# Positions padded to 80 rows and loaded third, their products ahead of the embedding's, fewer idle products, and the first statistics moved up

## The chip, the cores and the metric

The kernel runs on all 8 cores of one Trainium2 chip. Each core works on its own 8 of the 64 images and there is no exchange between cores. The metric is the device time in microseconds of the slowest core, as the median of several runs; lower is better.

A core has five engines that run side by side, each in its own order: TensorE (PE; its weight loads, PEld, overlap its products), VectorE (DVE), ScalarE (ACT), GpSimd (POOL) and SyncE (SP), which here issues nearly all transfers. Transfers run on 16 DMA engines. Engines wait for each other on semaphores only.

## The reference

One layer of a small vision tower. Images of 3 x 96 x 96 are cut into 36 patches of 768 numbers; a class token and the patches give 37 tokens of 256 numbers for each image:

```python
proj = einsum('bnf,df->bnd', patches, W) + b
h = concatenate([cls, proj], axis=1) + pos_enc          # 37 tokens of 256
h = h + attn(layernorm(h))    # layernorm again, token shift mixed with mk, mv, mr, K V R products,
                              # a scan S = S * decay + K over the tokens, (S * first + K) * V * sigmoid(R), Wo
h = h + ffn(layernorm(h))     # gate and up 256 -> 704, silu(gate) * up, down 704 -> 256
```

In `ffn`, weights and activations are first rounded to a 4-bit grid in blocks of 16 (scale = largest magnitude / 6).

## The kernel before

The 8 x 37 = 296 tokens of a core are cut into three tiles of 111, 121 and 64 tokens. Tiles 0 to 2 go through the embedding, the first normalisation, the token mixing in two groups (tile 0; tiles 1 and 2), the output mixing, the second normalisation, quantisation and the feed-forward products. At the same time the weights of the feed-forward stage are quantised: gate and up together in four parts (units 0 to 3), down in two (units 4 and 5). The order on each engine is written out by hand as a list of calls, and it isn't changed at run time.

**Loads.** SP issues them in this order: gate/up part 0, part 1, patches of tile 0, first half of the embedding weights, positions, second half, gate/up part 2, patches of tile 1, down weights, patches of tile 2, mixing weights, gate/up part 3. All but the positions are 128 partitions high. The positions are a table of 74 rows of 256 numbers: 37 rows of position encodings and 37 rows with the class token and the bias.

**The embedding on PE.** `embed(j)` (L1033) first multiplies a selection matrix with the positions (L1041), which places position, class token and bias in the bank of PSUM, and then adds six products of patches and weights (L1047). A float32 product leaves two records in the trace. Ahead of it PE multiplies the identity by itself (L1027, `keep_busy`): 8 times in `warm`, then 11 and 10 times, 29 in all.

**DVE at the start.** For a unit of weights DVE takes block maximum (L703), scale (L710), inverse (L716), scaled value (L722), then, around a step on ACT (L509), round (L743) and back (L749); a scaling (L326) ends it, on DVE for unit 0 and on POOL for unit 1. Behind `back_fused(1)` come `block_max(2)` and then, mixed with the further steps of unit 2, the statistics of the first embedded tile: `embed_stats` (L765), `embed_mean` (L771), `embed_variances` (L778). POOL makes small factors of them (`ln1_small`, L332), which ACT needs to write the normalised tile z (L446), which PE transposes (L1056). Then come ACT's and DVE's mixing (L475, L789), the projections (L1068), the scan (L799) and the output mixing (L1079, L1083), whose statistics are taken at L834.

Of the kernel before, what the change touches and what calls it, by code (L numbers as in the profile page):

```python
# [27 lines left out]
T = NP * NP + 1  # L28
C = 256
# [12 lines left out]
FIRST = [0, 111, 232]  # L42
COUNT = [111, 121, 64]
# [49 lines left out]
WARM = 8  # L93

SELECTED = 2 * T
SELECT_IMAGES = 4

STAT_BANK = 4
# [12 lines left out]
def bank_of(*job):  # L111

    return next((bank, jobs.index(job)) for bank, jobs in BANK_JOBS.items() if job in jobs)
# [24 lines left out]
def build(nc, patches, w_embed, vectors, w_mix, positions, w_gate_up, w_down, out):  # L138
# [3 lines left out]
    with ctx:  # L142
        def sb(name, shape, dt=F32):
            return ctx.enter_context(nc.sbuf_tensor(name, shape, dt))
# [4 lines left out]

        ident = sb("ident", [P, P])  # L150
        minus = sb("minus", [P, P], F32R)
        pos = sb("pos", [SELECTED, C])
        select = sb("select", [SELECTED, SELECT_IMAGES * T])
        vec = sb("vec", [P, 7, KC])
        one_minus = sb("one_minus", [P, 3, KC])
# [64 lines left out]
        full = [sem(f"bank_full{i}") for i in range(8)]  # L220
# [44 lines left out]
        @block.sync  # L265
        def _(sp):
            def load_part(i):
                i0, i1 = W_PARTS[i]
                sp.dma_start(gu_nat[:, i0:i1, :], w_gate_up[:, i0:i1, :]).then_inc(s_gu[i], 16)

            def load_patches(j):
                cols = slice(FC * FIRST[j], FC * (FIRST[j] + COUNT[j]))
                sp.dma_start(patch_t[:, cols], patches[:, cols]).then_inc(s_x[j], 16)

            def load_embed(i):
                half = slice(i * FC // 2, (i + 1) * FC // 2)
                sp.dma_start(w_t[:, half, :], w_embed[:, half, :]).then_inc(s_w[i], 16)

            def load_positions():
                sp.dma_start(pos[:, :], positions).then_inc(s_par, 16)  # L280

            def load_mixing():
                sp.dma_start(att_t[:, :, :, :], w_mix).then_inc(s_att, 16)

            def load_down():
                sp.dma_start(dn_nat[:, :, :], w_down).then_inc(s_dn, 16)

            load_part(0)
            load_part(1)
            load_patches(0)  # L290
            load_embed(0)
            load_positions()
            load_embed(1)
            load_part(2)
            load_patches(1)
            load_down()
            load_patches(2)
            load_mixing()
            load_part(3)
            for j in range(TILES):  # L300
                bank, used = bank_of("dn", j)
                sp.wait_ge(free[bank], used + 1)
                if j == LAST:
                    sp.dma_start(out_v[FIRST[j]:, 0:P], res[0:HALF, j, 0:P]).then_inc(s_out, 16)
                else:
                    for r0, r1 in STORES[j]:
                        sp.dma_start(out_v[FIRST[j] + r0:FIRST[j] + r1, :], res[r0:r1, j, :]).then_inc(s_out, 16)
            sp.wait_ge(s_out, 16 * (sum(len(rows) for rows in STORES[:LAST]) + KC))
# [380 lines left out]
        def _(dve):  # L689


            def block_max(u):
                n = rows_of[u]
                if u < len(W_PARTS):
                    dve.wait_ge(s_gu[u], 16)
                elif u < WU:
                    dve.wait_ge(s_dn, 16)
                elif u < WU + TILES:
                    dve.wait_ge(s_u2, u - WU + 1)
                else:  # L700
                    bank, used = bank_of("gu", *H_UNITS[u - WU - TILES])
                    dve.wait_ge(free[bank], used + 1)
                nc.vector.tensor_reduce(q_max[u][0:n, :], blocks(value[u]), AX.X, ALU.max,  # L703
                                        apply_absolute_value=True).then_inc(s_q[u], 1)

            def block_scale(u):

                n = rows_of[u]
                dve.wait_ge(s_q[u], MAX)
                nc.vector.tensor_scalar(q_scale[u][0:n, :], q_max[u][0:n, :], 1.0 / 6.0, 1e-12,  # L710
                                        ALU.mult, ALU.max).then_inc(s_q[u], 1)
# [55 lines left out]
            def embed_mean(j):  # L767
                n = COUNT[j]
                dve.wait_ge(s_bn1[j], 1)
                nc.vector.memset(mark[:, :], 0.0)  # L770
                nc.vector.bn_aggr(mv1[0:n, j, :], stats1[0:n, j, :]).then_inc(s_bn1[j], 1)  # L771

            def embed_variances(j):

                n = COUNT[j]
                dve.wait_ge(s_const, CONSTANTS)
                dve.wait_ge(s_bn1[j], 2)
                nc.vector.scalar_tensor_tensor(var1[0:n, j, :], cst[0:n, 4:6], mv1[0:n, j, 1:2], cst[0:n, 6:8],  # L778
                                               ALU.mult, ALU.add).then_inc(s_bn1[j], 1)
# [95 lines left out]
            round_fused(1)  # L875
            dequant(0)
            back_fused(1)
            block_max(2)
            embed_stats(0)
            embed_mean(0)  # L880
            block_scale(2)
            embed_variances(0)
            block_inverse(2)
            scaled(2)
            block_max(4)
# [127 lines left out]
        def _(pe):  # L1013
            def take(*job):

                bank, used = bank_of(*job)
                if used:
                    pe.wait_ge(free[bank], used)
                return banks[bank], full[bank]

            def keep_busy(times, *job):

                bank, used = bank_of(*job)
                if used:
                    pe.wait_ge(free[bank], used)
                for _ in range(times):
                    nc.tensor.matmul(banks[bank][:, 0:P], ident[:, :], ident[:, :], start=True, stop=True)  # L1027

            def warm():
                pe.wait_ge(s_const, CONSTANTS)  # L1030
                keep_busy(WARM, "em", 2)

            def embed(j):  # L1033

                n = COUNT[j]
                ps, done = take("em", j)
                if j == 0:
                    pe.wait_ge(s_select, 1)
                    pe.wait_ge(s_par, 16)
                at = FIRST[j] % T  # L1040
                nc.tensor.matmul(ps[0:n, 0:C], select[:, at:at + n], pos[:, :], start=True, stop=False)  # L1041
                pe.wait_ge(s_x[j], 16)
                for c in range(FC):
                    if j == 0 and c % (FC // 2) == 0:
                        pe.wait_ge(s_w[2 * c // FC], 16)
                    at = FC * FIRST[j] + c * n
                    last = nc.tensor.matmul(ps[0:n, 0:C], patch_t[:, at:at + n], w_t[:, c, :],  # L1047
                                            start=False, stop=(c == FC - 1))
                last.then_inc(done, 1)
# [172 lines left out]
                last.then_inc(done, 1)  # L1222

            warm()
            keep_busy(11, "em", 2)
            keep_busy(10, "k", 0)
            embed(0)
            turn_weights(0)
            embed(1)
# [62 lines left out]
def _layout(inputs):  # L1292

    import numpy as np

    def on_contraction(w):
        return w.T.reshape(-1, P, w.shape[0]).transpose(1, 0, 2)

    x = inputs["x"].reshape(IMAGES, CH, NP, PATCH, NP, PATCH).transpose(1, 3, 5, 0, 2, 4)
    x = x.reshape(FC, P, IMAGES, NP * NP)  # L1300
    patches = np.zeros((P, FC, IMAGES, T), x.dtype)
    patches[:, :, :, 1:] = x.transpose(1, 0, 2, 3)
    patches = patches.reshape(P, FC, CORES, TOK)
    own = [np.concatenate([patches[:, :, c, FIRST[j]:FIRST[j] + COUNT[j]].reshape(P, -1) for j in range(TILES)], axis=1)
           for c in range(CORES)]
    att = [inputs["L0_attn_" + n] for n in ("time_mix_k", "time_mix_v", "time_mix_r", "ln_w", "ln_b",
                                            "time_decay", "time_first", "Wk", "Wv", "Wr", "Wo")]
    gate, up = inputs["L0_ffn_w_gate"], inputs["L0_ffn_w_up"]
    gate_up = np.concatenate([gate, up])
    bias = np.broadcast_to(inputs["L0_tok_b"], (T - 1, C))  # L1310
    add = np.concatenate([inputs["L0_tok_cls_token"][0], bias])
    shared = {
        "w_embed": on_contraction(inputs["L0_tok_W"]),
        "vectors": np.stack([v.reshape(KC, P) for v in att[:7]]).transpose(2, 0, 1),
        "w_mix": np.stack([on_contraction(w) for w in att[7:]], axis=1),
        "positions": np.concatenate([inputs["L0_tok_pos_enc"][0], add]),
        "w_gate_up": gate_up.reshape(NU, P, C).transpose(1, 0, 2),
        "w_down": inputs["L0_ffn_w_down"].reshape(KC, P, INNER).transpose(1, 0, 2),
    }
    shared = {name: np.ascontiguousarray(a) for name, a in shared.items()}  # L1320
    return [{"patches": np.ascontiguousarray(p), **shared} for p in own]
# [16 lines left out]
```

## Time and profile before

| what | before |
|---|---|
| runs, median (lowest to highest) | 67.79 us (67.73 to 67.93) |
| profiled execution, span of the slowest core | 65.6 us |
| spans of the eight cores | 65.1 to 65.6 us |
| PE busy | 59.1 us, 90% |
| DVE busy | 53.6 us, 82% |
| ACT busy | 42.4 us, 65% |
| POOL busy | 31.7 us, 48% |
| loads and stores | 5.38 MB |

The span runs from the first to the last instruction of a core; for the profiled execution it is the time that is given, and a run's time contains what lies around it as well. The profile names engines, lines and tiles; busy shares are means over stages with different limits, and PE's contains the idle products.

### The profile page before, as it was taken

To read this page: it belongs to the slowest core of one execution; us is meant where nothing else is said; L and a number is where in the kernel's file an instruction comes from. 1 tells how busy PE (TensorE), PEld (TensorE's weight loads), DVE (VectorE), ACT (ScalarE), POOL (GpSimd) and SP (SyncE) were. 2 spreads that over 40 slices of the span, in tenths; PEclk is the share of its full clock that TensorE was granted. 3 is DMA by queue.
4 is the path that set the end of the run, shared out by engine and by line. 5 is a ranking of instruction groups with operands and counts; after the bars stand their busy time and mean duration, and the time that the engine had idled before them with its cause. 6 is when DMAs were issued, how large, how long until landed. Compare 5 with 4: busy or idle time off the path is not lost. (4 is left out here: it accounts for less than half of the span.)

```text
span 65.6 us, 1195 instructions; the slowest of 8 cores (65.1 to 65.6 us)
## 1 busy us (share of the span) xinstructions
PE 59.1 (90%) x355; PEld 48.2 (73%) x355; DVE 53.6 (82%) x161; ACT 42.4 (65%) x108; POOL 31.7 (48%) x65
## 2 busy tenths in 40 slices
PE   0799999999999999969979987999999999999920
PEld 0799999878866798859956465789787266888800
DVE  0039899999989999999899997999989899997210
ACT  0761774007879969999999879974734867463100
POOL 5500000019518379817999797159697925700000
PEclk9999999999999999999999999999999999999999
DMA  0598999999951000000000000000000000000221
GB/s 0 178 189 222 298 290 298 327 316 315 347 225 46 0 0 5 0 5 0 5 0 0 0 0 0 10 0 0 0 0 0 0 0 0 0 10 5 69 76 40
DMA packets 2259, 5.38 MB, mean 82 GB/s; under 512 B 410, under 2 KB 972, under 8 KB 2124
## 3 DMA queue, kind: packets, MB, share of 16 engines
q1 hardware_dynamic: 2028, 5.25, 26.9%
q10 hardware_dynamic: 224, 0.04, 0.4%
q8 instruction: 3, 0.05, 0.3%
q14 instruction: 4, 0.03, 0.2%
HBM read 4.99 MB, written 0.30 MB: 81 GB/s over the span
## 5 line engine op out<-in xcount | busy, mean ns | idle before, releaser
L1027 PE MATMUL bank<-ident 128*128 128x128 f32 x74 | 12.2, 335 | 2.4 <-POOL cst L341 2.0
L1027 PEld LDWEIGHTS bank<-ident 128*128 128x128 f32 x74 | 11.7, 247 | 2.7 <-POOL cst L341 2.0
L326 POOL TENSOR_TENSOR gu_nat<-gu_nat,q_scale 128x768 f32<-128x768 f32 (+1 forms) x3 | 4.0, 1349 | 12.0 <-DVE gu_nat L749 11.9
L1047 PE MATMUL bank<-w_t,patch_t 128*111 128x256 f32 (+2 forms) x36 | 8.3, 379 | 0.0
L1128 PE MATMUL bank<-gu_t,x_dqt 128*111 128x512 f32 (+3 forms) x36 | 8.2, 380 | 0.0
L1068 PE MATMUL bank<-mixed,att_t 128*128 128x111 f32 (+1 forms) x48 | 7.0, 299 | 0.5 <-issue 0.5
L703 DVE TENSOR_REDUCE bank<-gu_nat 128x48 f32<-128x768 f32 (+1 forms) x4 | 3.5, 885 | 4.6 <-DMA gu_nat<-in_w_gate_up 4.6
L1128 PEld LDWEIGHTS bank<-gu_t,x_dqt 128*111 128x111 f32 (+1 forms) x36 | 6.2, 178 | 1.4
L1047 PEld LDWEIGHTS bank<-w_t,patch_t 128*111 128x111 f32 (+2 forms) x36 | 6.0, 165 | 1.8
L1068 PEld LDWEIGHTS bank<-mixed,att_t 128*128 128x128 f32 x48 | 6.6, 191 | 0.7 <-issue 0.7
L561 ACT ACTIVATE gu_full<-bank 128x384 f32<-128x384 f32 (+1 forms) x8 | 3.4, 468 | 4.1 <-PE bank L1198 4.1
L1182 PE MATMUL bank<-dn_t,h_dqt 128*111 128x256 f32 (+3 forms) x24 | 5.9, 382 | 0.0
L716 DVE RECIPROCAL bank<-q_scale 128x48 f32<-128x48 f32 (+9 forms) x17 | 5.2, 308 | 0.2
L509 ACT ACTIVATE q_abs<-gu_nat 128x768 bf16<-128x768 f32 (+1 forms) x4 | 3.1, 787 | 3.2 <-DVE gu_nat L722 3.2
L326 POOL TENSOR_TENSOR hid<-hid,q_scale 111x256 f32<-111x256 f32 (+3 forms) x6 | 3.6, 620 | 2.6 <-DVE hid L749 2.5
L1182 PEld LDWEIGHTS bank<-dn_t,h_dqt 128*111 128x111 f32 (+3 forms) x24 | 4.0, 179 | 0.9 <-ACT h_dqt L546 0.3
L546 ACT ACTIVATE h_dqt<-bank 128x222 f32<-128x222 f32 (+5 forms) x8 | 2.7, 353 | 2.9 <-PE bank L1157 2.9
L332 POOL TENSOR_TENSOR ln<-mv,cst 111x1 f32<-111x1 f32 (+2 forms) x6 | 2.1, 345 | 5.3 <-DVE mv L771 3.2
L536 ACT ACTIVATE silu<-bank 111x256 f32<-111x256 f32 (+5 forms) x8 | 2.8, 351 | 2.4 <-PE bank L1128 2.1
L475 ACT ACTIVATE mixed<-xt,vec 128x111 f32<-128x111 f32 (+1 forms) x12 | 3.9, 420 | 0.0
L789 DVE SCALAR_TENSOR_TENSOR mixed<-xt,one_minus,mixed 128x108 f32<-128x108 f32 (+1 forms) x12 | 3.7, 355 | 0.0
L722 DVE SCALAR_TENSOR_TENSOR gu_nat<-gu_nat,bank 128x768 f32<-128x768 f32 (+1 forms) x4 | 3.5, 881 | 0.1
(103 smaller groups left out, 139.5 us busy)
## 6 DMA issues: line engine op xcount, KB each, us to landing
gu_nat<-in_w_gate_up SPq DMA_DIRECT2D x3, 384.0 KB, 6.1
att_t<-in_w_mix SPq DMA_DIRECT2D x1, 1024.0 KB, 14.6
w_t<-in_w_embed SPq DMA_DIRECT2D x2, 384.0 KB, 8.8
dn_nat<-in_w_down SPq DMA_DIRECT2D x1, 704.0 KB, 12.7
patch_t<-in_patches SPq DMA_DIRECT2D x1, 363.0 KB, 10.9
patch_t<-in_patches SPq DMA_DIRECT2D x1, 333.0 KB, 7.3
gu_nat<-in_w_gate_up SPq DMA_DIRECT2D x1, 256.0 KB, 14.5
patch_t<-in_patches SPq DMA_DIRECT2D x1, 192.0 KB, 12.6
```

Source lines behind the costliest of these rows:

```text
L326: engine.tensor_tensor(blocks(v), blocks(v), q_scale[u][0:n, :].unsqueeze(2).broadcast_to([n, nb, BLK]), ALU.mult).then_inc(s_q[u], 1)
L475: nc.scalar.activation(mixed[:, m, k, lo:hi], xt[:, k, lo:hi], ACT.Copy, scale=vec[:, m, k:k + 1]).then_inc(s_mix, 1)
L561: nc.scalar.activation(gu_full[:, k, lo:hi], banks[bank][:, 0:hi - lo], ACT.Copy).then_inc(s_full, 1)
L703: nc.vector.tensor_reduce(q_max[u][0:n, :], blocks(value[u]), AX.X, ALU.max, apply_absolute_value=True).then_inc(s_q[u], 1)
L716: nc.vector.reciprocal(q_inv[u][0:n, :], q_scale[u][0:n, :]).then_inc(s_q[u], 1)
L722: nc.vector.scalar_tensor_tensor(v, v, -BELOW_ONE, q_inv[u][0:n, :].unsqueeze(2).broadcast_to([n, nb, BLK]), ALU.mult, ALU.mult).then_inc( ...
L789: nc.vector.scalar_tensor_tensor(own, prev, one_minus[:, m, k:k + 1], own, ALU.mult, ALU.add).then_inc(s_mixed, 1)
L1027: nc.tensor.matmul(banks[bank][:, 0:P], ident[:, :], ident[:, :], start=True, stop=True)
L1047: last = nc.tensor.matmul(ps[0:n, 0:C], patch_t[:, at:at + n], w_t[:, c, :], start=False, stop=(c == FC - 1))
L1068: last = nc.tensor.matmul(ps[:, d * w:(d + 1) * w], att_t[:, m, k, d * P:(d + 1) * P], mixed[:, m, k, lo:hi], start=(k == 0), stop=(k == K ...
L1128: last = nc.tensor.matmul(both(ps[0:n, 0:2 * cn]), x_dqt[a][:, j, k, 0:n], both(gu_t[w][:, k, :])[:, :, c0:c0 + cn], start=(a == w == k == ...
L1182: last = nc.tensor.matmul(ps[0:n, 0:C], h_dqt[0:rows, j, at, t0:t0 + n], dn_t[0:rows, c, :], start=begin, stop=end)
```

## The change

The positions get six rows of zeros (80 rows) and are loaded third, ahead of the first patches. The three products with the positions become calls of their own (`place`), all three ahead of the first embedding; `embed` then only adds to what they left in the banks. The products still read 74 rows. The idle products go from 8 + 11 + 10 to 8 + 6. On DVE the statistics, mean and variances of the first tile stand ahead of the block maximum of unit 2.

```diff
+POS_ROWS = 80
-        pos = sb("pos", [SELECTED, C])
+        pos = sb("pos", [POS_ROWS, C])
             load_part(0)
             load_part(1)
+            load_positions()
             load_patches(0)
             load_embed(0)
-            load_positions()
             load_embed(1)
...
             back_fused(1)
-            block_max(2)
             embed_stats(0)
             embed_mean(0)
+            embed_variances(0)
+            block_max(2)
             block_scale(2)
-            embed_variances(0)
             block_inverse(2)
...
+            def place(j):
+                n, at = COUNT[j], FIRST[j] % T
+                ps, done = take("em", j)
+                pe.wait_ge(s_select, 1)
+                pe.wait_ge(s_par, 16)
+                nc.tensor.matmul(ps[0:n, 0:C], select[:, at:at + n], pos[0:SELECTED, :], start=True, stop=False)
+
             def embed(j):
                 n = COUNT[j]
-                ps, done = take("em", j)
-                if j == 0:
-                    pe.wait_ge(s_select, 1)
-                    pe.wait_ge(s_par, 16)
-                at = FIRST[j] % T
-                nc.tensor.matmul(ps[0:n, 0:C], select[:, at:at + n], pos[:, :], start=True, stop=False)
+                bank, used = bank_of("em", j)
+                ps, done = banks[bank], full[bank]
                 pe.wait_ge(s_x[j], 16)
...
             warm()
-            keep_busy(11, "em", 2)
-            keep_busy(10, "k", 0)
+            keep_busy(6, "em", 2)
+            place(0)
+            place(1)
+            place(2)
             embed(0)
...
-        "positions": np.concatenate([inputs["L0_tok_pos_enc"][0], add]),
+        "positions": np.concatenate([inputs["L0_tok_pos_enc"][0], add, np.zeros((POS_ROWS - SELECTED, C), add.dtype)]),
```

## Rows read from the trace of the kernel before

**Rows 1.** The spans of the cores.
```profile
core 1: 65.2 us, clock 1.000
...
core 3: 65.6 us, clock 1.000
...
core 5: 65.1 us, clock 1.000
```
**Rows 2.** Chain that ended last, core 7: start us, us, what.
```profile
2.60 9.01 DMA pos<-in_positions
...
12.40 2.59 PE bank L1047 x12
...
26.19 0.70 ACT xt L464 x2
```
**Rows 3.** PE's instructions in order of time, core 7: start, us, what, idle before.
```profile
2.00 8.09 PE L1027 MATMUL bank<-ident 128*128 128x128 f32 x58 [2.00 <-POOL cst L341]
11.75 0.66 PE L1041 MATMUL bank<-pos,select 74*111 74x256 f32 x2 [1.66 <-DMA pos<-in_positions]
```
**Rows 4.** The same of core 4.
```profile
2.00 9.69 PE L1027 MATMUL bank<-ident 128*128 128x128 f32 x58 [2.00 <-POOL cst L341]
```
**Rows 5.** Stretches of core 4: us; PE, PEld, DVE, ACT, POOL; clock, DMA share, GB/s.
```profile
5.50:6.00 0.50, 0.50 (x4) 0.50 (x3) 0.46 (x1) 0.00 (x0) 0.00 (x0) 1.00 1.11 272
...
9.00:10.00 1.00, 1.00 (x12) 1.00 (x11) 1.00 (x2) 0.35 (x2) 0.00 (x0) 1.00 1.03 332
20.00:20.50 0.50, 0.50 (x4) 0.34 (x3) 0.50 (x3) 0.50 (x3) 0.34 (x2) 1.00 0.12 49
```
**Rows 6.** DVE's instructions in order of time, core 1.
```profile
4.88 0.96 DVE L703 TENSOR_REDUCE bank<-gu_nat 128x48 f32<-128x768 f32 x1 [4.88 <-DMA gu_nat<-in_w_gate_up]
...
14.48 0.95 DVE L703 TENSOR_REDUCE bank<-gu_nat 128x48 f32<-128x768 f32 x1
15.34 0.42 DVE L765 BATCH_NORM_STATS2 stats<-bank 111x6 f32<-111x256 f32 x1
15.81 0.18 DVE L771 BATCH_NORM_AGGREGATE mv<-stats 111x2 f32<-111x6 f32 x1
...
16.10 0.22 DVE L778 SCALAR_TENSOR_TENSOR var<-cst,mv 111x2 f32<-111x2 f32 x1
...
17.60 0.89 DVE L703 TENSOR_REDUCE bank<-dn_nat 128x44 f32<-128x704 f32 x1
18.39 0.42 DVE L765 BATCH_NORM_STATS2 stats<-bank 121x6 f32<-121x256 f32 x1
...
20.96 1.05 DVE L789 SCALAR_TENSOR_TENSOR mixed<-xt,one_minus,mixed 128x108 f32<-128x108 f32 x4
...
23.50 0.62 DVE L799 TENSOR_TENSOR_SCAN s_sb<-decay_t,bank 128x222 f32<-128x222 f32 x1
...
27.04 0.68 DVE L722 SCALAR_TENSOR_TENSOR gu_nat<-gu_nat,bank 128x512 f32<-128x512 f32 x1
27.85 0.43 DVE L834 BATCH_NORM_STATS2 stats<-bank 111x6 f32<-111x256 f32 x1
```
**Rows 7.** DVE of core 3, the second tile's statistics.
```profile
18.70 0.43 DVE L765 BATCH_NORM_STATS2 stats<-bank 121x6 f32<-121x256 f32 x1 [0.34 <-PE bank L1047]
```
**Rows 8.** DVE of core 4, the block maximum of part 1.
```profile
7.29 0.96 DVE L703 TENSOR_REDUCE bank<-gu_nat 128x48 f32<-128x768 f32 x1 [0.32 <-DMA gu_nat<-in_w_gate_up]
```
**Rows 9.** SP's issues of the embedding weights, core 4.
```profile
2.16 0.43 SPq L277 DMA_DIRECT2D w_t<-in_w_embed  x1
...
3.00 0.34 SPq L277 DMA_DIRECT2D w_t<-in_w_embed  x1
```
**Rows 10.** The embedding weights' tile, core 4: from issue to landing, two transfers.
```profile
DMA to landing us min/median/max: 8.2/8.8/9.4
```
**Rows 11.** DVE of core 7, block maxima of parts 0 and 1.
```profile
4.70 0.96 DVE L703 TENSOR_REDUCE bank<-gu_nat 128x48 f32<-128x768 f32 x1 [4.70 <-DMA gu_nat<-in_w_gate_up]
...
7.31 0.95 DVE L703 TENSOR_REDUCE bank<-gu_nat 128x48 f32<-128x768 f32 x1
```

## The prediction

> **What bounds the kernel now.** I read the spans of the cores first, because the metric is the slowest core. All eight lie between 65.1 and 65.6 us at one granted clock [rows 1], so no core is an accident, and a change has to help nearly all of them. The median of the runs, 67.79 us, lies 2.19 us above the slowest profiled span; I take that as fixed and add it to every span that I work out.
>
> The chain of work that ended last, on core 7, was read next [rows 2]. It begins with a transfer. The positions are issued at 2.60 us and land 9.01 us later, at 11.61, and from there TensorE runs through the three embeddings and the first projections until 26.19, where ScalarE takes over. On core 7 PE had finished its idle products (29 of them, two records each) at 10.09 and then waited 1.66 us for the positions; on core 4 the same 58 records took until 11.69 and there was no wait [rows 3, 4]. So PE's real work starts at about 11.7 us on both, held by the positions on the one and by the idle products on the other.
>
> Why the positions are late is told by the stretches of core 4 [rows 5]. In the middle of the loading all 16 DMA engines are busy at 332 GB/s. At the end, from 20.0 to 20.5, the share is 0.12 at 49 GB/s, that is two engines of 16. The only load that isn't 128 rows high (besides the small vectors) is the positions' 74 rows, 74 KB. I read this as those rows lying on two engines, which then stay behind in every later load.
>
> Then I read VectorE, because PE is not the only engine without a pause: on core 1 DVE goes from the first weights to the first scan with hardly a gap [rows 6]. On core 3 it waits 0.34 us for the second embedding [rows 7].
>
> **The change, part by part.**
>
> *Positions.* 80 rows are 80 KB. On all 16 engines they cost 81,920 bytes / 332 GB/s = 0.25 us of the queue; on two, at 49 GB/s, 1.67 us. I take the first, since the nearest loads, of 128 rows, are a multiple of 16 rows high as 80 is, and keep all engines busy [rows 5]. Third in the queue they land behind the second weight part. Core 4's DVE waited for that part until 7.29 [rows 8], so the positions are there by about 7.55 in place of 11.61. SP spends 0.34 to 0.43 us on an issue and has all of the first six out by 3.4 [rows 9], long ahead of any landing that matters, so the moved issue costs nothing on SP; without that cover the first patches and weights would come 0.43 later.
>
> The Trainium skill (DMA: Bandwidth & Descriptors, "Why a DMA increments its semaphore by 16 and not by 1") says that such a transfer takes the largest number of engines up to 16 that divides its slowest dimension: 2 for 74 rows and 16 for 80. The 0.12 share agrees for the 74; no run has shown the 80 yet. By the rule the positions cost the 0.25 us.
>
> *Embedding weights.* Their waits from issue to landing on core 4 are 8.2 and 9.4 us [rows 10]; the first half, issued at 2.16, lands at 10.36, the second, issued at 3.00, at 12.4 (the other way round the second would be ahead of the first). The first half is now 0.25 later, 10.6. The second no longer sits behind two late engines: 393,216 bytes / 332 GB/s = 1.18 us after the first, 11.8; the worst case is the old 12.4.
>
> *Idle products.* 14 in place of 29, 28 records. In the low stretch four records pass in 0.5 us, in the high one twelve in 1 us [rows 5]; these are the rates of the 1.2 and 2.4 GHz levels, though the granted clock reads 1.00 in both. All low: 2.0 + 28 x 0.213 = 8.0 us. On core 7, where all 58 fitted into 8.09, the rise lies near 4.7 and 28 records end near 6.5. Both are around the positions' landing.
>
> *The three place products.* Each has two records of the embedding's width, and those take 2.59 / 12 = 0.216 us [rows 2]: 0.43 each, 1.3 for all three, from at the latest 8.0, so done by 9.3, or by 10.6 at the low level; both ahead of the weights. So they leave PE's busy stretch.
>
> *First embedding.* It starts 0.14 us after the weights' landing (as 11.61 to 11.75 before) and takes 2.59 [rows 2]: 10.6 + 0.14 + 2.59 = 13.3, with the last drain 13.5 us, in place of 12.40 + 2.59 = 15.0. With the second half at 12.4 it would be 13.9. PE is therefore about 1.5 us ahead after the first embedding, and another 0.43 ahead after each of the other two.
>
> *First statistics moved up.* They now stand right behind the last step of weight part 1 and ahead of the block maximum of part 2. DVE is in order, so the maximum and everything behind it now waits for the first embedding. On core 1 that step made room at 14.48, where the maximum started [rows 6]; the embedding at 13.5 to 13.9 is in time, and nothing is added. But the interleaving is lost. Before, mean, scale, variances and inverse were mixed, and the stretch from one maximum (14.48) to the next (17.60) took 3.12 us. Now the steps depend each on the one before: statistics to mean 0.47, mean to variances 0.18 + 0.04, variances to maximum 0.14 (their 0.22 less 0.08, by which neighbours that need nothing of each other overlap, as 15.34 against 14.48 + 0.95), and then the four steps of a unit alone, which took 4.70 to 7.31 = 2.61 us on core 7 [rows 11]. Sum 3.44: DVE loses 0.32 us. Below, the loss is 0 if the waits hide; above I go to 0.45.
>
> *What is late next.* On GpSimd the normalisation's small steps stand behind the scaling of part 1, which is released by the same unmoved step of DVE; z(0) comes hardly earlier, and PE will stand still at the first transpose. I leave up to 0.8 us for that, out of a lead of 1.5 + 2 x 0.43 = 2.4: 1.6 us are left at the end of the third embedding, and nothing waits for it there, because the first projection needs mixed operands that DVE makes (at 20.96 + 1.05 on core 1). What then sets the pace is DVE. On core 1 the second statistics started at 18.39 with no wait, and go to 18.71; the mixing from 20.96 to 21.28; the first scan from 23.50 to 23.82, less 0.08 that it waited for PE, 23.74. The statistics behind the first output mixing start at 27.85, which is 0.21 after scaled part 3 would have let them (27.04 + 0.68 - 0.08); PE is now ahead there, so 27.85 + 0.32 - 0.08 - 0.21 = 27.88. From this point to the end core 1 took 65.2 - 27.85 = 37.35, so it ends at 65.2 again.
>
> On core 3, the slowest, the 0.34 wait and 0.08 of lost overlap go as well: 0.32 - 0.42 - 0.20 - 0.21 = -0.5, and 65.6 becomes 65.1. The slowest core of the changed kernel is then one whose first weights land late, as core 1's (4.88 us, against 4.70 on core 7 [rows 6, 11]): **65.25 us, a gain of 0.35; 65.25 + 2.19 = 67.45 us**.
>
> **The rivals.**
>
> *A. The reordering costs nothing on DVE.* Then 0.32 more is gained, 67.1. For it: part of the small steps may overlap. Against it: unit 0 and unit 1 show the same gaps wherever a step needs the one just before.
>
> *B. No change.* The first weights land at a time of its own on each core [rows 6, 11], and DVE now hangs on it alone; with one core at 5.1, or the reordering at 0.45 and ScalarE's own chain gaining only part, the slowest core stays at 65.5 to 65.7: 67.6 to 67.9.
>
> *C. Slower: the clock.* Between the last place product (8.8 on a core like 7) and the first embedding (10.75) PE now stands still for up to 2 us. If the clock falls there, the twelve records of the first embedding take 0.43 in place of 0.216 each, 2.6 us more, and it ends at 16.0; DVE waits from 14.45 to 16.0 with the whole quantisation behind it, 1.55 + 0.32 - 0.5: 69.2 us. It turns against the change once the embedding ends later than about 14.8. Against it: on core 7 a wait of 1.66 us was followed by records at 0.216 us. The Trainium skill (TensorE: Matmul & The Clock Gate, "HAM oscillation — how this bites in real kernels") tells of kernels in which waits for loads between bursts of products put the clock back each time; by that rule it would be these 69.2 us.
>
> *D. Slower: the padding doesn't spread the rows.* Then 1.67 us goes ahead of the first weights on two engines: 10.36 + 1.67 = 12.0, the embedding ends at 14.9, and DVE waits 0.45; the 0.2 that PE was to gain ahead of the output mixing goes too: 67.45 + 0.45 + 0.2 = 68.1. Against it: the loads with all engines busy.
>
> **How the numbers follow.** The sum as it stands, 67.2 to 67.6, has 0.52; A and what lies below it 0.14 (66.8 to 67.2); B 0.20; C 0.10; D 0.04. Predicted is 67.45. The range from 66.9 to 68.0 leaves out C, D and a little of A, about 0.17. Its own range for the likeliest case is 67.2 to 67.65. A change of 0.3% is 0.2 us, about what a measurement of this kernel can tell from no change: faster is the sum up to 67.59 and A, less a small part, 0.60; same 0.24, mostly B; slower 0.16, C, D and a part of B.
>
> **What would show it.** Right: no wait for positions; the place products near 7.5 to 9; the first embedding ending near 13.5 at the high level; all 16 DMA engines ending together about 1.5 us earlier; DVE's first statistics at 14.3 to 14.5 without a wait, 3.4 us between the two maxima's starts and the statistics', and no wait of the second statistics for PE. Wrong: four records of the first embedding in more than 1 us (C), a two-engine tail (D), 3.1 us for the DVE stretch (A), or ScalarE or GpSimd, not DVE, as what is waited for at the projections.

## The result and the profile after

The changed kernel takes 68.47 us (median of ten runs, 68.16 to 74.43) beside 67.81 us (67.37 to 68.01) for the kernel before: a ratio of 1.0085, 95% interval 1.0058 to 1.0112. It is slower by 0.6 to 1.1%; the prediction was 67.45 us, faster. Ratios are taken over the fast runs of each kernel (six of these ten; the profiled one is not among them), and the counts of cores below leave out only runs in which a whole die fell behind (three of these ten). The profiled execution took 68.26 us, 1.76 above its slowest span; over all runs here that distance is about 1.8 us, not the 2.19 of the prediction, which had set a median against the spans of one other execution.

The spans of the cores come first, as for [rows 1].

```profile
core 1: 65.5 us, clock 1.000
...
core 4: 66.3 us, clock 0.971
core 5: 66.5 us, clock 0.974
```

Two cores have lost part of the clock and end last. But core 1, at full clock, is longer than in [rows 1] too (65.5 against 65.2), although its first weights landed 0.7 us earlier: its first block maximum starts at 4.18 us, against 4.88 in [rows 6]. So there are two losses to look for.

PE in order of time on core 1, then on core 5 (start, us, what, idle before; answers to [rows 3, 4]):

```profile
2.00 4.91 PE L1028 MATMUL bank<-ident 128*128 128x128 f32 x28 [2.00 <-POOL cst L342]
7.80 1.66 PE L1040 MATMUL bank<-pos,select 74*111 74x256 f32 x6 [0.89 <-DMA pos<-in_positions]
10.80 2.81 PE L1052 MATMUL bank<-w_t,patch_t 128*111 128x256 f32 x12 [1.34 <-DMA w_t<-in_w_embed]
```

```profile
7.42 1.66 PE L1040 MATMUL bank<-pos,select 74*111 74x256 f32 x6 [0.62 <-DMA pos<-in_positions]
11.19 4.50 PE L1052 MATMUL bank<-w_t,patch_t 128*111 128x256 f32 x12 [2.11 <-DMA w_t<-in_w_embed]
```

The positions land at 7.1 to 7.7 on the eight cores, in place of 11.6 on core 7; the places are done by 9.6, and on core 1 the first embedding ends at 13.6. On core 5 it takes 4.50 us. The stretches of core 5 tell why (columns as in [rows 5]; PEclk is the seventh, ahead of the DMA share):

```profile
12.00:13.00 1.00, 1.00 (x4) 0.77 (x3) 1.00 (x2) 0.00 (x0) 0.00 (x0) 0.50 1.03 313
13.00:14.00 1.00, 1.00 (x4) 0.77 (x3) 1.00 (x2) 0.00 (x0) 0.00 (x0) 0.50 1.00 329
...
20.00:20.50 0.50, 0.50 (x4) 0.34 (x3) 0.50 (x3) 0.50 (x3) 0.00 (x0) 1.00 0.02 8
```

The granted clock is 0.50, the 1.2 GHz level, and four records fall into 1 us (those cut by its ends counted), where core 1 has six. The last line is the tail of the loading: 0.02 of the engines at 8 GB/s against 0.12 at 49 GB/s on core 4 before [rows 5]. Core 5 has no such tail, but cores 0, 1, 3 and 4 still show 0.12 to 0.15 in this stretch. From 20.5 on only core 1 moves data, where seven cores did before; so the loading ends about 0.5 us earlier, not the forecast 1.5.

The embedding weights, whose two transfers answer to [rows 10], on core 5:

```profile
DMA to landing us min/median/max: 8.4/8.8/9.2
```

The second half takes 9.2 us (8.9 on core 4) in place of 9.4 on core 4. Issued at about 3.1, it lands at 12.3 (12.0 on core 4), where the prediction had 11.8 and before 12.4: the weights are hardly earlier, and they are what PE now waits for.

Now VectorE of core 1, which answers to [rows 6], and under it GpSimd of the same core:

```profile
14.02 0.43 DVE L766 BATCH_NORM_STATS2 stats<-bank 111x6 f32<-111x256 f32 x1
14.49 0.18 DVE L772 BATCH_NORM_AGGREGATE mv<-stats 111x2 f32<-111x6 f32 x1
...
14.79 0.91 DVE L779 SCALAR_TENSOR_TENSOR var<-cst,mv 111x2 f32<-111x2 f32 x1
15.62 0.95 DVE L704 TENSOR_REDUCE bank<-gu_nat 128x48 f32<-128x768 f32 x1
...
18.21 0.89 DVE L704 TENSOR_REDUCE bank<-dn_nat 128x44 f32<-128x704 f32 x1
19.01 0.42 DVE L766 BATCH_NORM_STATS2 stats<-bank 121x6 f32<-121x256 f32 x1
```

```profile
14.18 1.50 POOL L327 TENSOR_TENSOR gu_nat<-gu_nat,q_scale 128x768 f32<-128x768 f32 x1 [11.63 <-DVE gu_nat L750]
```

The chain of waits of core 1 (start us, us, what; [rows 2] is the same view of core 7) goes through this place:

```profile
1.21 5.78 DMA gu_nat<-in_w_gate_up
...
14.79 0.91 DVE var L779
15.69 0.88 DVE bank L704
...
19.08 0.77 ACT xt L465 x2
```

It no longer begins with the positions but with a weight part, and VectorE leads it until ScalarE takes over. On this core the statistics start without a wait, as forecast, and so do the second ones. But the variances, 111 x 2 elements, take 0.91 us; in [rows 6] the same instruction took 0.22. It ends at 15.70, with GpSimd's scaling of unit 1 (14.18 + 1.50 = 15.68). No idle time is shown; the wait is inside the instruction. The stretch from the statistics to the maximum of part 4 is 4.19 us, where the prediction has 3.44 and before had 3.12. All six cores whose first embedding was not delayed show 0.91. Cores 4 and 5 show 0.22, as on core 5:

```profile
15.73 0.43 DVE L766 BATCH_NORM_STATS2 stats<-bank 111x6 f32<-111x256 f32 x1 [1.22 <-PE bank L1052]
...
16.50 0.22 DVE L779 SCALAR_TENSOR_TENSOR var<-cst,mv 111x2 f32<-111x2 f32 x1
```

There the statistics wait 1.22 us for the slow embedding, and by then GpSimd has finished. So in this execution a core pays either the one loss or the other, and no core pays nothing.

### The profile page after: what moved, and what is told of

It is laid out like the page before. It is cut to its first block and busy times, and to the rows that moved or that the text cites. A ratio compares the mean times of both kernels' runs of the same rounds, so it can differ in the third digit from the quotient of the medians.

```text
span 66.5 us, 1137 instructions; the slowest of 8 cores (65.4 to 66.5 us)
## 1 busy us (share of the span) xinstructions
PE 56.5 (85%) x325; PEld 44.1 (66%) x325; DVE 53.6 (81%) x161; ACT 42.3 (64%) x108; POOL 31.7 (48%) x65
## 5 line engine op out<-in xcount | busy, mean ns | idle before, releaser
L1052 PE MATMUL bank<-w_t,patch_t 128*111 128x256 f32 (+2 forms) x36 | 10.1, 439 | 2.1 <-DMA w_t<-in_w_embed 2.1
L1052 PEld LDWEIGHTS bank<-w_t,patch_t 128*111 128x111 f32 (+2 forms) x36 | 6.8, 195 | 4.8 <-issue 2.5
L1028 PE MATMUL bank<-ident 128*128 128x128 f32 x44 | 7.4, 325 | 2.4 <-POOL cst L342 2.0
L1028 PEld LDWEIGHTS bank<-ident 128*128 128x128 f32 x44 | 6.8, 235 | 2.7 <-POOL cst L342 2.0
## 6 DMA issues: line engine op xcount, KB each, us to landing
att_t<-in_w_mix SPq DMA_DIRECT2D x1, 1024.0 KB, 13.2
patch_t<-in_patches SPq DMA_DIRECT2D x1, 363.0 KB, 10.2
patch_t<-in_patches SPq DMA_DIRECT2D x1, 192.0 KB, 11.2
```

## The experiments

Two theories. **P**: the moved variances, which read two operands from SBUF (two pairs of columns of `cst`; a column of `mv1` is the factor), cannot go on while GpSimd's scaling holds what they share. **C**: only the fallen clock costs, and the order is worth the predicted 0.32.

Results of all runs. "Full" is the median span of the cores whose mean granted clock was at least 0.98; "fallen" counts the others among all core runs. Beside the experiments the kernel before has a full span of 65.2 to 65.3 and takes 67.5 us.

| kernel | us, median | ratio to before (95%) | full | fallen |
|---|---|---|---|---|
| the change | 68.47 | 1.0085 (1.0058 to 1.0112) | 65.7 | 19 of 56 |
| the change, again | 67.96 | 1.0064 (1.0035 to 1.0093) | 65.6 | 5 of 80 |
| + ten idle products | 68.01 | 1.0067 (1.0037 to 1.0097) | 65.7 | 0 of 96 |
| + ten, one-operand variances | 67.46 | 0.9991 (0.9967 to 1.0016) | 65.3 | 0 of 96 |
| + ten, old order | 66.92 | 0.9924 (0.9891 to 0.9956) | 64.7 | 0 of 64 |
| old order | 66.81 | 0.9896 (0.9855 to 0.9937) | 64.6 | 3 of 48 |
| old order, again | 67.01 | 0.9931 (0.9900 to 0.9962) | 64.7 | 6 of 56 |
| old order + five | 67.07 | 0.9940 (0.9913 to 0.9967) | 64.7 | 0 of 96 |
| variances behind the maximum | 67.46 | 0.9971 (0.9933 to 1.0010) | 64.7 | 7 of 88 |
| the same + five | 67.11 | 0.9935 (0.9908 to 0.9963) | 64.7 | 0 of 88 |
| old order, 74 rows | 68.33 | 0.9994 (0.9958 to 1.0030) | 64.7 | 33 of 96 |
| before + early padded load | 67.21 | 0.9963 (0.9937 to 0.9990) | 64.9 | 0 of 96 |

**VectorE's order put back.**

```diff
+            block_max(2)
             embed_stats(0)
             embed_mean(0)
-            embed_variances(0)
-            block_max(2)
             block_scale(2)
+            embed_variances(0)
```

> The changed kernel with VectorE's order put back: block_max(2) ahead of the first statistics, the first variances behind block_scale(2); padding, third load and early places stay. Theory P (the shared port): with the new order the first variances, a VectorE operation with two operands in SBUF, run into GpSimd's scaling of unit 1 and take 0.91 us in place of 0.22 on every core at full clock, so VectorE loses 1.07 us ahead of its next unit. Then here the variances take 0.2 us everywhere, the stretch from the first statistics to block_max(4) falls from 4.19 to about 3.1 us on full-clock cores, their spans fall by 0.7 to 1.0 us, and the kernel takes 67.3 to 67.6 us. Theory C (the clock alone): only the cores whose clock falls in the first embedding set the time; the full-clock cores gain no more than the 0.32 us that the prediction gave to the order, and the kernel takes 67.7 to 68.2 us, the slowest cores still being those whose granted clock is 0.97.

66.81 us, a ratio of 0.9896: below both expectations, far on P's side. VectorE of core 1:

```profile
13.78 0.95 DVE L704 TENSOR_REDUCE bank<-gu_nat 128x48 f32<-128x768 f32 x1
...
15.40 0.22 DVE L779 SCALAR_TENSOR_TENSOR var<-cst,mv 111x2 f32<-111x2 f32 x1
...
16.90 0.89 DVE L704 TENSOR_REDUCE bank<-dn_nat 128x44 f32<-128x704 f32 x1
```

The stretch is 3.12 again and the variances take 0.22, at 15.40, when GpSimd's scaling on this core (13.94 + 1.50 = 15.44) is at its end. The full spans fall by 1.0 to 1.1 us. What is left of the change makes the kernel 0.6 to 1.5% faster than before.

**Ten idle products ahead of the first embedding.**

```diff
             place(2)
+            keep_busy(10, "k", 0)
             embed(0)
```

> The changed kernel with ten idle products put between the third place and the first embedding, so that PE is at work until the weights land; VectorE's order stays as changed. Both theories expect the granted clock to stay at full on all eight cores and the first embedding to take about 2.8 us everywhere. Theory P: the variances then meet GpSimd's scaling on all eight cores (0.91 us each), and the kernel still takes 67.9 to 68.2 us, no faster than before. Theory C: with the clock kept, the predicted 67.45 us appears (67.2 to 67.6).

68.01 us. No core of 96 lost the clock, each first embedding of the profiled run took 2.75 us, and the kernel is still slower than before. That ends C as the explanation. The price of the variances is now seen sharply, because the filler makes the statistics start later on some cores. VectorE of core 0:

```profile
15.08 0.44 DVE L779 SCALAR_TENSOR_TENSOR var<-cst,mv 111x2 f32<-111x2 f32 x1
```

GpSimd of core 0:

```profile
14.01 1.50 POOL L327 TENSOR_TENSOR gu_nat<-gu_nat,q_scale 128x768 f32<-128x768 f32 x1 [11.45 <-DVE gu_nat L750]
```

VectorE of core 1:

```profile
15.04 0.83 DVE L779 SCALAR_TENSOR_TENSOR var<-cst,mv 111x2 f32<-111x2 f32 x1
```

GpSimd of core 1:

```profile
14.36 1.50 POOL L327 TENSOR_TENSOR gu_nat<-gu_nat,q_scale 128x768 f32<-128x768 f32 x1 [11.80 <-DVE gu_nat L750]
```

The variances end at 15.52 and 15.87, GpSimd's scaling at 15.51 and 15.86. Their length is whatever is left of it: 0.26 to 0.91 us over the eight cores, not 0.91 on all as expected.

**Filler and old order together** (both edits above).

> Both edits: ten idle products ahead of the first embedding and VectorE's order of before. What is left of the change is the earlier, padded positions and the early places. Theory P: neither loss is left; 67.1 to 67.4 us, 0.7 us or more below the run with the filler alone. Theory C: the same as the run with the filler alone within 0.3 us.

66.92 us, 0.2 below P's range and 1.1 us below the filler alone, more than the 0.7 that P asked for. C's "the same within 0.3" is wrong.

**Filler, new order, variances of one operand.** Each variances step is two instructions, with the constants as immediates.

```diff
-                nc.vector.scalar_tensor_tensor(var1[0:n, j, :], cst[0:n, 4:6], mv1[0:n, j, 1:2], cst[0:n, 6:8], ...)
+                nc.vector.tensor_scalar(var1[0:n, j, 0:1], mv1[0:n, j, 1:2], 1.0, EPS, ...)
+                nc.vector.tensor_scalar(var1[0:n, j, 1:2], mv1[0:n, j, 1:2], 1.0 + EPS, EPS * EPS, ...)
```

> The filler and the changed order of VectorE, but the first, second and third variances are each made by two operations that read one SBUF operand (a scale and an added constant as immediates) in place of one that reads two and multiplies by a column of constants. Theory P, a conflict of two SBUF reads with GpSimd: each of the two takes about 0.1 to 0.2 us although GpSimd's scaling of unit 1 still runs, the variances end 0.5 us sooner, and the kernel is 0.4 to 0.6 us faster than with the filler alone (67.4 to 67.7). If instead the variances wait for something else that ends with GpSimd's scaling (a semaphore, or any SBUF access), the first of the two operations takes 0.7 us or more and the time is that of the run with the filler alone.

67.46 us, as P expected. Core 0, VectorE, then GpSimd:

```profile
14.11 0.43 DVE L767 BATCH_NORM_STATS2 stats<-bank 111x6 f32<-111x256 f32 x1
...
14.87 0.15 DVE L780 TENSOR_SCALAR var<-mv 111x1 f32<-111x1 f32 x1
14.94 0.14 DVE L782 TENSOR_SCALAR var<-mv 111x1 f32<-111x1 f32 x1
15.00 0.95 DVE L705 TENSOR_REDUCE bank<-gu_nat 128x48 f32<-128x768 f32 x1
...
17.59 0.89 DVE L705 TENSOR_REDUCE bank<-dn_nat 128x44 f32<-128x704 f32 x1
```

```profile
14.21 1.50 POOL L328 TENSOR_TENSOR gu_nat<-gu_nat,q_scale 128x768 f32<-128x768 f32 x1 [11.66 <-DVE gu_nat L751]
```

Both instructions run at 0.15 us in the middle of GpSimd's scaling, and a maximum over 768 elements runs there at its usual 0.95. They wait for the same semaphores as the single one did, so it is not a semaphore that stopped it; what the section on the chip and its cores says, that engines wait for each other on semaphores only, does not hold here. What differs is the second SBUF operand, and with it the kind of instruction. That the kind alone does not do it is seen later on core 1 of the changed kernel, where the same kind, with its second operand in PSUM (`bank`), runs beside a scaling by GpSimd and neither gets longer (0.95 us for 768 elements with GpSimd idle, at 6.62 on core 1 of the kernel before, makes 0.87 for these 704):

```profile
26.62 0.88 DVE L723 SCALAR_TENSOR_TENSOR dn_nat<-dn_nat,bank 128x704 f32<-128x704 f32 x1
```

```profile
26.57 1.50 POOL L327 TENSOR_TENSOR gu_nat<-gu_nat,q_scale 128x768 f32<-128x768 f32 x1
```

The stretch is 3.48 us: with the collision out of the way, the predicted 3.44 was right to 0.04. The full span falls by 0.4 only, to 65.3, against 64.7 with the old order and the same filler. The stretch gives 0.36 of that difference; on some cores the statistics also wait for the embedding, which the filler delays.

The Trainium skill (SBUF — State Buffer, "Who interferes with whom") says that a VectorE instruction with two SBUF inputs contends with a GpSimd instruction that reads SBUF, that whichever starts first keeps the shared pair for its whole length while the other is blocked, and that VectorE instructions with at most one SBUF input don't contend outside certain fast modes. The traces agree: 0.91 us against 0.22 for the two-operand form, 0.15 for the one-operand form.

**One line moved: the variances behind the maximum.**

```diff
             embed_mean(0)
-            embed_variances(0)
             block_max(2)
+            embed_variances(0)
             block_scale(2)
```

> The changed kernel with one line moved: the first variances go behind block_max(2); the first statistics and the mean stay ahead of it; no filler. Theory P: on cores at full clock the variances come as GpSimd's scaling of unit 1 ends and take 0.2 to 0.4 us, and block_max(4) comes about 13.0 us after the first weights' maximum in place of 13.8; the cores whose clock falls still wait for PE ahead of the first statistics and set the end: 67.2 to 67.8 us. A theory by which the new order costs for another reason (the statistics themselves, the wait for PE) expects 68.0 to 68.4 us, as with the change.

67.46 us, inside P's range. On core 0:

```profile
13.89 0.42 DVE L766 BATCH_NORM_STATS2 stats<-bank 111x6 f32<-111x256 f32 x1
...
14.46 0.93 DVE L704 TENSOR_REDUCE bank<-gu_nat 128x48 f32<-128x768 f32 x1
15.29 0.28 DVE L779 SCALAR_TENSOR_TENSOR var<-cst,mv 111x2 f32<-111x2 f32 x1
...
17.09 0.89 DVE L704 TENSOR_REDUCE bank<-dn_nat 128x44 f32<-128x704 f32 x1
```

The stretch is 3.20 us. So moving the statistics and the mean up costs 0.08; of the 1.07 us that the change loses, 0.99 hang on the one line with the variances. The full spans agree: 64.7 against 65.7. What remains of the time is the clock, which fell on 7 of 88 cores: the four runs without a fallen core took 66.70 to 67.11 us, the seven with one 67.39 to 67.86.

**The same with five idle products**, which takes the fallen clock away as well.

> The changed kernel with both losses mended in the least way: the first variances one line later, behind block_max(2), and five idle products between the third place and the first embedding. The one-line move left 64.7 us as the median span of the cores at full clock, and one core in eight, on which the clock fell, at 65.9. With the filler all eight should keep the clock: 66.8 to 67.1 us, 0.9 to 1.0% below the kernel before. If the clock falls in spite of five products, 67.3 to 67.6 us as without them.

67.11 us, ratio 0.9935: both losses are gone and no core fell, but the gain is 0.65%, short of the expected 0.9 to 1.0.

**The changed kernel again, and the old order again**, on one chip with the run above.

> The changed kernel once more, unaltered, so that it stands on one chip beside the next two. Both theories expect the 1.006 to 1.011 of the first comparison. Its cores sort by clock: by theory P the cores that keep it have spans 0.4 to 0.6 us longer than those of the kernel before, which alone makes it no faster; by theory C those cores are no longer than before's and only the others are.

> The run with VectorE's old order once more, on the chip of the other two. PE's program ahead of the first embedding is that of the changed kernel, so the clock should fall about as often (31 of 80 core runs there, 3 of 48 in the first run of this kernel). If the wait behind block_max(2) hides most of such a fall, as the first run has it (0.4 us left of 1.0), it takes 66.8 to 67.3 us; if the first run was low because the clock seldom fell on that chip, 67.2 to 67.6 us.

The change repeats, at 1.0064. Its profiled run has no fallen core at all:

```profile
core 3: 65.8 us, clock 1.000
...
core 7: 65.8 us, clock 1.000
```

That execution took 67.60 us and is still no faster than the 67.50 of before. In the ten runs counted five cores of 80 fell, against 19 of 56 in the first comparison: how often varies from one comparison to the next. (The 31 of 80 in the expectation takes in all ten runs of the first comparison.) The old order gave 67.01 us, within its expectation.

**Old order with five idle products.**

> The old order of VectorE and five idle products (not ten) between the third place and the first embedding. With ten the clock held, but the embedding began 0.3 to 0.9 us later than without; with none it began at 10.4 to 10.9 us and two cores lost the clock and 0.4 us of span. If five keep the clock and let the embedding start at about 10.5 us, every core's span is its first weights' landing plus 60.0 to 60.2 us and the kernel takes 66.6 to 66.8 us; if the clock falls on some cores all the same, 66.8 to 67.0 us.

A miss: the clock held everywhere, and it is 67.07 us, not 66.6 to 66.8. The full span is 64.7 with or without the filler. With the old order the clock fell on 9 of 104 cores, and there block_max(2) covers part of the wait (65.0 to 65.1 us for the fallen cores), so there was little to win. No version beats the old order alone; its two measurements, 0.9896 and 0.9931, and those with filler overlap.

**Old order with 74 rows.**

```diff
-POS_ROWS = 80
+POS_ROWS = 74
```

> As the run with VectorE's old order, but with the positions at 74 rows: third load, early places, no padding. If the padding matters (without it the transfer sits on two of the sixteen DMA engines and pushes back what is queued behind it there), the positions land 1 us or more later than the 7.4 to 7.9 us of the changed kernel, the first embedding's weights land later too, and it takes 67.1 to 67.8 us. If only the order of the loads matters, 66.7 to 66.9 us, the same as with 80 rows.

The places begin at 8.2 to 9.0 us, against 7.0 to 7.9 with 80 rows, so the padding does bring the positions about 1 us earlier. The rest of the expectation fails: the first embedding starts at 10.2 to 11.2, hardly later than with 80 rows (10.4 to 10.9), and the full span is the same 64.7. What differs is the clock: 33 of 96 cores fell, some to a mean of 0.949. The ratio of 0.9994 rests on the five of twelve runs in which no core fell below 0.973; the median of all, 68.33 us, is 1.2% above the kernel before. On the same chip the run with the variances behind the maximum, with 80 rows and the same PE program, had 7 of 88 fallen. So in these runs the padding is worth its place, by the clock and not by the queue: with 74 rows PE stood still ahead of the places (up to 1.26 us) and again ahead of the embedding. Why that costs the clock more often stays open.

**The kernel before with the padded, early load alone.**

> The kernel before with the padding to 80 rows and the third load alone: each place stays inside its embedding, the 21 idle products stay, VectorE's order stays. If the early load alone brings the gain of the first half, no PE waits for pos any more, the first embedding starts when its idle products end (10.3 to 10.8 us), the second statistics find PE done, and the span of a core is its first weights' landing plus 60.1 to 60.4 us as with the old order of VectorE: 66.8 to 67.2 us. If the places must also be ahead of the weights (1.3 us of PE work out of the way), the embeddings end 0.7 to 1.3 us later, VectorE waits for PE again at the second statistics, and it takes 67.3 to 67.6 us.

67.21 us, ratio 0.9963, at the upper edge of the first case. Seven cores of the profiled run reach the 60.1 to 60.5 us behind their first weights. Core 4 doesn't, because its 29 idle products end late:

```profile
2.01 9.54 PE L1028 MATMUL bank<-ident 128*128 128x128 f32 x58 [2.01 <-POOL cst L342]
```

So the early load alone gives a third to a half of what the old order with all of PE's part gives (0.37% against 0.69 and 1.04%), though the intervals overlap. The rest is put down to fewer idle products and early places, which no run separates.

## Why the prediction was wrong

*What held.* The positions landed at 7.1 to 7.7 us (forecast 7.55), the places were done by 9.6 (9.3), the first embedding ended at 13.2 to 13.6 on five cores and at 14.1 on a sixth (13.5), and on these six the first and second statistics found PE done. Rival A had put all that at 67.1 us, 0.7 less than before; the old order, which takes the loss on VectorE out, measured 0.7 us (ratio 0.9896) and 0.5 us (0.9931). One term on the way was off without moving that: the second half of the weights landed at 12.0 and 12.3 on cores 4 and 5, not at 11.8.

*The step that failed* is "First statistics moved up", in its term "variances to maximum 0.14 (their 0.22 less 0.08 ...)". The 0.22 was taken from a row where the variances stand behind the maximum [rows 6]. It measured 0.83 us (14.79 to 15.62), 0.69 more, because the move puts the instruction into GpSimd's scaling. The prediction had that scaling in view under "What is late next", but counted it for GpSimd's own steps alone. Mean to variances was 0.30 and not 0.22. These two, 0.77, less 0.02 in the unit's own four steps (2.59 for 2.61), are the difference between 4.19 and 3.44. It then travels to the end undiminished: counted from each core's first block maximum, the first scan, the last block maximum and the end are all about 1.0 us later on full-clock cores than with the old order (19.56 against 18.53 at the scan). A loss of 1.07 instead of 0.32 turns the forecast gain of 0.35 into a loss of 0.4, the 65.7 of the full spans against 65.2 to 65.3.

The kernel before had shown both what GpSimd does there and what such a meeting costs. GpSimd of its core 1, and VectorE of the same core:

```profile
14.64 1.50 POOL L326 TENSOR_TENSOR gu_nat<-gu_nat,q_scale 128x768 f32<-128x768 f32 x1 [12.09 <-DVE gu_nat L749]
16.09 0.19 POOL L332 TENSOR_TENSOR ln<-mv,cst 111x1 f32<-111x1 f32 x1
...
19.30 0.86 POOL L332 TENSOR_TENSOR ln<-mv,cst 121x1 f32<-121x1 f32 x1 [1.77 <-DVE mv L771]
```

```profile
19.16 0.96 DVE L314 TENSOR_TENSOR gu_nat<-gu_nat,q_abs 128x768 f32<-128x768 f32 x1
```

The same one-element step took 0.19 us at 16.09 and 0.86 at 19.30, where it ended (20.16) with a VectorE instruction of two operands (20.12). And the first line says that GpSimd was busy until 16.14: the old place of the variances, 16.10, was at its very end, the new one in its middle. A step that is moved has to be laid against what the other engine does at its new time.

*Rival C* named the second loss, at 0.10. The clock did fall, on 19 of 56 cores in the first comparison and on 5 of 80 in the second. Its price was not 69.2 us: a fallen core's span was 66.3 against 65.7 at full clock, 0.6 more. The twelve records took 4.50 us and not the 5.2 of its sum, and late statistics find GpSimd finished and the variances at 0.22. How much of the 1.0085 it makes is not resolved: with the clock kept everywhere the ratio is 1.0067, and the intervals overlap. Nor is it settled which standstill costs the clock: behind waits of 1.34 us (core 4) and 2.11 (core 5) it fell, behind waits of 1.34 (core 1) and 1.90 (core 3) in the same execution it stayed, all or nearly so (0.995). The Trainium skill (TensorE: Matmul & The Clock Gate, "HAM oscillation — how this bites in real kernels"), which the prediction weighed, describes that kind of loss; the rows agree that it happens here, but only on some cores.

*Rival D* did not come: it had the first weights at 12.0, and the first embedding, which waits for them, started at 10.1 to 11.2. That the 80 rows lie on all engines is argued from the early landing and from the run with 74 rows; the tail on four cores is not explained. The sum's base was off too: the 2.19 between span and time is in both times and so leaves the forecast gain as it is, but with 1.8 the same sum would have said 67.05.

## What to carry to other kernels

When an instruction is moved, look up what the neighbouring engine runs at its new time, not only what it depends on: here a two-operand step on VectorE of 0.22 us lasted until the GpSimd instruction that it met had ended, up to 0.91, and the profile shows it as a longer instruction, not as a wait. A duration from a row holds for the place of that row. And an experiment that restores one line tells more than the sum: here the change had a gain of 0.5 to 0.7 us in it that a single misplaced line took back.

## What was not expected of the hardware

The blocked time is inside the instruction's own record (0.26, 0.44, 0.57, 0.83, 0.90 and 0.91 us for the same 111 x 2 elements in one execution), so neither idle time nor a releaser points at it. And idle products as short as five between two stretches of PE's work kept the mean granted clock at 0.987 or more on all 184 core runs counted, but with the old order they moved the time little (67.07 us with them, 66.81 and 67.01 without).
